# Splitting attention's normalised rows on GpSimd and turning them by one DMA per batch

**Trace summary.** One profiled execution on the slowest core, in us unless ns is written; L12 is line 12 of the kernel. 1 busy time (PEld: TensorE's weight loads), 2 busy tenths in 40 slices (PEclk: granted clock), 3 DMA queues, 4 the chain that ended last, 5 costly groups with the idle time before them and its releaser, 6 DMA issues.

```text
span 1663.0 us, 42374 instructions
## 1 busy us (share of the span) xinstructions
PE 1530.9 (92%) x14774; PEld 1112.8 (67%) x14777; DVE 1053.8 (63%) x1856; ACT 837.1 (50%) x1257; POOL 898.9 (54%) x1123
## 2 busy tenths in 40 slices
PE   3689999999999999977888889999999999999996
PEld 2345555555555555533777778888888888888885
DVE  7568888888888888867377877753333333333332
ACT  1266666666666666655232235534444444444442
POOL 2145555555555555544114667737666666666652
PEclk9699999999999999988699999999999999999999
DMA  2333333333333333353956744346655566556652
GB/s 82 96 90 90 116 116 107 105 112 107 105 113 105 101 110 113 96 124 77 197 162 179 196 113 101 96 110 106 99 103 100 98 102 104 97 99 104 99 81 36
DMA packets 283849, 180.76 MB, mean 109 GB/s; under 512 B 161201, under 2 KB 274353, under 8 KB 283698
## 3 DMA queue, kind: packets, MB, share of 16 engines
q1 hardware_dynamic: 244914, 130.39, 30.4%
q0 software_dynamic: 30208, 35.81, 14.1%
q10 hardware_dynamic: 8576, 12.58, 2.3%
HBM read 84.04 MB, written 60.30 MB: 87 GB/s over the span
## 4 chain that ended last, share of the span: by engine, by line
PE 69%; DVE 10%; DMA 7%; SPq 5%; issue 3%; ACT 3%; POOL 3%; DVEq 0%; POOLq 0%; ACTq 0%
PE bank L1571 20%; PE pair_s L1845 14%; PE bank L1706 7%; PE bank L1845 7%; PE pair_t L1845 7%; PE pair_s L1633 4%; SPq L440 3%; PE pair_t L1680 3%; PE bank L1741 3%; DMA qk_d<-qkl 2%; ACT prob L876 2%; DVE early L1494 1%; PE pair_s L1653 1%; POOL prob L683 1%; PE bank L1722 1%
## 5 line engine op out<-in xcount | busy, mean ns | idle before, releaser
L876 ACT ACTIVATE prob<-pair_t 128x1024 f32<-128x1024 f32 x320 | 327.7, 1024 | 231.0 <-PE pair_t L1680 226.1
L683 POOL TENSOR_SCALAR_AFFINE_SELECT prob<-prob 128x256 f32<-128x256 f32 (+1 forms) x448 | 199.3, 459 | 332.2 <-ACT prob L876 327.7
L803 POOL DMA_INDIRECT out_x<-ysb,tok_rows x136 | 218.8, 1609 | 166.2 <-ACT ysb L1011 115.5
L985 ACT CAST early<-early 128x512 f16<-128x512 f32 (+1 forms) x208 | 125.3, 602 | 336.7 <-DVE early L1494 336.7
L1500 DVE TENSOR_TENSOR early<-early 128x512 f16<-128x512 f32 (+1 forms) x208 | 139.8, 672 | 141.5 <-ACT early L985 141.5
L1494 DVE SCALAR_TENSOR_TENSOR early<-pair_s,h_s,sg 128x512 f32<-128x512 f32 (+1 forms) x104 | 75.9, 730 | 236.9 <-PE pair_s L1845 233.7
L1571 PE MATMUL bank<-wbuf,early 128*128 x1632 | 190.3, 273 | 5.2 <-issue 3.8
L1845 PE MATMUL pair_s<-xt,wbuf 128*128 128x256 f16 (+1 forms) x1728 | 193.9, 267 | 0.1
L765 POOL DMA_INDIRECT tok_d<-tok_w,dest_i x128 | 136.6, 1067 | 104.2 <-DVE dest_i L1420 52.8
L1706 PE MATMUL bank<-prob,v_op 128*32 128x512 f32 (+3 forms) x2048 | 181.0, 448 | 5.2 <-POOL prob L683 5.2
L1151 DVE TENSOR_REDUCE mx<-pair_s 128x2 f32<-128x1024 f32 x128 | 156.8, 1225 | 44.3 <-PE pair_s L1653 42.7
(11 more groups left out here) (274 smaller groups left out, 2751.0 us busy)
## 6 DMA issues: line engine op xcount, KB each, us to landing
q_op<-qk_d SPq DMA_DIRECT2D x192, 64.0 KB, 2.6
k_op<-qk_d SPq DMA_DIRECT2D x192, 64.0 KB, 2.7
x_in<-in_L_attn_x SPq DMA_DIRECT2D x16, 512.0 KB, 4.1
qk_d<-qkh SPq DMA_DIRECT2D x32, 256.0 KB, 2.2
qk_d<-qkl SPq DMA_DIRECT2D x32, 256.0 KB, 2.6
xres<-in_L_attn_x SPq DMA_DIRECT2D x16, 512.0 KB, 4.7
x_d<-x SPq DMA_DIRECT2D x32, 256.0 KB, 2.2
xhl_d<-xhl SPq DMA_DIRECT2D x32, 256.0 KB, 2.6
```

Source lines behind the costliest of these rows:

```text
L683: last = nc.gpsimd.affine_select(out=v, in_=v, compare_op=ALU.is_ge, fill=0.0, base=0, pattern=[[0, v.shape[1]], [1, P]], channel_multipli ...
L803: pool.indirect_dma_start(out=out, out_offset=bass.IndirectOffsetOnAxis(ap=tok_rows[:, k, 0:1], axis=0), in_=ysb[:, k % ROWS_AHEAD], in_of ...
L876: nc.scalar.activation(prob[:, half, u].rearrange("p a n -> p (a n)"), pair_t[:].rearrange("p a n -> p (a n)"), ACT.Exp, scale=exp_by).the ...
```

**Old kernel.**

| what | value |
| --- | --- |
| median of 3 runs (lowest to highest) | 1665.31 us (1664.85 to 1670.92) |
| profiled execution, its span | 1663.0 us |
| busy over the span: PE, DVE, ACT, POOL | 1530.9, 1053.8, 837.1, 898.9 us |
| the stretch 600 to 640 us: PE, DVE, ACT, POOL busy | 38.53, 34.62, 27.90, 22.29 us |
| the stretch 400 to 440 us: the same | 37.86, 33.92, 25.85, 20.77 us |
| weight loads of the scores waiting for DVE's maxima (L1151), 100 to 700 us | 51.2 us, 69 times |
| ACT's exponentials waiting for PE's second scores, 100 to 700 us | 173.9 us, 193 times |
| split of the turned rows, mean of one: ACT cast, DVE subtraction | 0.58, 0.69 us |
| GpSimd on 128x512: cast to 16 bits, subtraction to 16 bits, mean of one | 0.61, 1.16 us |
| granted TensorE clock, 140 us to 700 us | 1.00 |

**Reference program.**

```python
x = x + attn(layernorm(x), W_attn, b_attn, W_proj, b_proj)
# in attn, with T = 512, C = 256, H = 16, hd = 16:
qkv = x @ W_attn + b_attn
q, k, v = jnp.split(qkv, 3, axis=2)      # q and k are then rotated by head index
att = softmax(where(causal, einsum('bhqd,bhkd->bhqk', q, k) / sqrt(hd), -inf))
y = einsum('bhqk,bhkd->bhqd', att, v)
return y @ W_proj + b_proj
# then: x = x + moe(x), top 2 of 8 experts and a shared one
```

**Change tried.** GpSimd splits the normalised rows in two fp16 parts, a tile of 128 rows at a time, and one transposing DMA per batch, from SBUF to SBUF, writes all columns to `xn_t`. The transposes on TensorE and the two splits from PSUM are gone. The weights' parts are fp16, the values' third is scaled like the other two, and the copy of the values multiplies the scale back.

```diff
@@ sizes and tiles
-        wah = sb_a("wah", [P, 2, 3 * C], F32R)
-        wal = sb_a("wal", [P, 2, 3 * C], F32R)
+        wah = sb_a("wah", [P, 2, 3 * C], F16)
+        wal = sb_a("wal", [P, 2, 3 * C], F16)
...
-        xh = sb_a("xh", [P, 2, T], F32R)
-        xl = sb_a("xl", [P, 2, T], F32R)
+        xn_hl = sb_a("xn_hl", [P, NT, 2 * C], F16)
+        xn_t = sb_a("xn_t", [P, NT * 2 * CC, P], F16)
@@ slots (group, unit) of a batch
-        XN_T, XN_HIGH, XN_LOW = ((0, 1), (0, 2)), ((0, 1), (0, 2)), ((0, 1), (0, 3))
+        XN_SPLIT, XN_COLUMNS = ((2, 4), (3, 0), (3, 1), (3, 2)), (3, 3)
...
-        NORMALISE = ((2, 2), (2, 3), (2, 3), (3, 3))
+        NORMALISE = ((2, 2), (2, 3), (2, 4), (3, 0))
@@ SyncE
+            def xn_columns(n):
+
+                sp.wait_ge(S["xnl_done"], NT * (n + 1))
+                sp.sem_inc(S["sp_passed"], 1)
+                if some(n):
+                    sp.wait_ge(S["qk_in"], 4 * n)
+                    sp.wait_ge(S["v_in"], 2 * n)
+                    sp.sem_inc(S["sp_passed"], 1)
+                sp.dma_start_transpose(xn_t[:], xn_hl[:].rearrange("p t n -> p (t n)")).then_inc(S["xn_cols"], 16)
...
+            xn_columns(0)
             sp.wait_ge(S["k_filled"], 1)
             for j in range(2):
                 store_qk(0, 0, j)
                 for third in range(3):
                     for a in range(2):
                         load_qk(0, 0, j, third, a)
+            xn_columns(1)
...
+                        if nxt2 and (g, s) == XN_COLUMNS:
+                            xn_columns(b + 2)
@@ GpSimd
+            def xn_split(n, t):
+
+                pool.wait_ge(S["xn_done"], NT * n + t + 1)
+                pool.sem_inc(S["pool_passed"], 1)
+                if t == 0 and some(n):
+                    pool.wait_ge(S["xn_cols"], 16 * n)
+                    pool.sem_inc(S["pool_passed"], 1)
+                high = xn_hl[:, t, 0:C]
+                nc.gpsimd.tensor_copy(high, xn[:, t]).then_inc(S["xnh_done"], 1)
+                pool.wait_ge(S["xnh_done"], NT * n + t + 1)
+                nc.gpsimd.tensor_tensor(xn_hl[:, t, C:], xn[:, t], high, ALU.subtract).then_inc(S["xnl_done"], 1)
...
             input_rstd(0)
+            for t in range(NT):
+                xn_split(0, t)
...
             input_rstd(1)
+            for t in range(NT):
+                xn_split(1, t)
...
+                            for t in range(NT):
+                                if (g, s) == XN_SPLIT[t]:
+                                    xn_split(b + 2, t)
@@ ScalarE
-            def xn_high(n, c, src=ps_q):
-                act.wait_ge(S["xnT_in"], 2 * n + c + 1)
-                if some(4 * n):
-                    act.wait_ge(S["qk_in"], 4 * n)
-                nc.scalar.copy(xh[:, c, :], src[:]).then_inc(S["xh_done"], 1)
@@ VectorE
-            def xn_low(n, c, src=ps_q):
-                dve.wait_ge(S["xh_done"], 2 * n + c + 1)
-                nc.vector.tensor_tensor(xl[:, c, :], src[:], xh[:, c, :].bitcast(F32),
-                                        ALU.subtract).then_inc(S["xl_done"], 1)
...
-                    last = nc.vector.tensor_tensor(
-                        v_op[:, par, 2 * j + t, :, 0:HD],
-                        src[:, 256 * t:256 * t + 256].rearrange("p (h d) -> p h d", d=HD),
-                        bvb[:].rearrange("p (h d) -> p h d", d=HD), ALU.add)
+                    last = nc.vector.scalar_tensor_tensor(
+                        out=v_op[:, par, 2 * j + t, :, 0:HD],
+                        in0=src[:, 256 * t:256 * t + 256].rearrange("p (h d) -> p h d", d=HD), scalar=v_scale[:],
+                        in1=bvb[:].rearrange("p (h d) -> p h d", d=HD), op0=ALU.mult, op1=ALU.add)
...
-                for s in range(2):
+                for s in range(3):
                     w_s = wa[:, :, 256 * s:256 * s + 256]
                     last = nc.vector.tensor_scalar(w_s, w_s, qk_scale[:, s:s + 1], None, ALU.mult)
@@ TensorE
-            def transpose_xn(n, c, out=None):
-
-                pe.wait_ge(S["xn_done"], n + 1)
...
-                for t in range(NT):
-                    last = nc.tensor.transpose(out[:, P * t:P * (t + 1)], xn[:, t, P * c:P * (c + 1)], ident[:])
-                last.then_inc(S["xnT_in"], 1)
+            def columns(part, c):
+
+                return xn_t[:].rearrange("p (t a c) n -> p a c t n", a=2, c=CC)[:, part, c]
...
             def project_qk(n, i, out=None):
-                if out is not None or i == 0:
-                    pe.wait_ge(S["xl_done"], 2 * n + 2)
+                if out is not None:
+                    pe.wait_ge(S["xn_cols"], 16)
+                elif i == 0:
+                    pe.wait_ge(S["xn_cols"], 16 * n + 16)
+                    pe.wait_ge(S["qkl_done" if n == 1 else "qkf_done"], 4 * n)
...
                 products(out[:], [((wah[:, c, col:col + P], wal[:, c, col:col + P]),
-                                    (xh[:, c, :], xl[:, c, :])) for c in range(2)]).then_inc(S["qk_in"], 1)
+                                    (columns(0, c), columns(1, c))) for c in range(2)]).then_inc(S["qk_in"], 1)
...
-                                [((xh[:, c, tok], xl[:, c, tok]),
+                                [((xn_t[:, at + c, :], xn_t[:, at + CC + c, :]),
                                   (wah[:, c, 2 * C:], wal[:, c, 2 * C:])) for c in range(2)])
```

More of the change, by code:

```diff
@@ L137, in build @@
         shared_raw = early[:, 0:SLOT // 2]
-        wah = sb_a("wah", [P, 2, 3 * C], F32R)
-        wal = sb_a("wal", [P, 2, 3 * C], F32R)
+        wah = sb_a("wah", [P, 2, 3 * C], F16)
+        wal = sb_a("wal", [P, 2, 3 * C], F16)
         wp = sb_a("wp", [P, 2, C], F32)
         bcol = sb_a("bcol", [P, 4], F32)
[L142 to L145, removed]
+        qk_max = sb_a("qk_max", [P, 3], F32)
+        qk_top = sb_a("qk_top", [P, 3], F32)
+        qk_inv = sb_a("qk_inv", [P, 3], F32)
+        qk_scale = sb_a("qk_scale", [P, 3], F32)
+        v_scale = sb_a("v_scale", [P, 1], F32)
         exp_scale = sb_a("exp_scale", [P, 1], F32)
@@ L247, in build @@
                  "pool_const attn_w qk_topped biascols scales_done "
-                 "xn_done shift_done xnT_in xh_done xl_done qk_in qkf_done qkh_done qkl_done v_in v_done "
+                 "xn_done shift_done xnh_done xnl_done xn_cols qk_in qkf_done qkh_done qkl_done v_in v_done "
                  "s_in max_done m_in m_done mrow_in t_in exp_done sel_done pv_in o_done "
@@ L265, in build @@
         xhl_stored = [S["xhl_out0"], S["xhl_out1"]]
-        XN_BANK, QK_BANK, V_BANK = (ps_q, ps_y), (ps_s[0], ps_s[1], ps_o, ps_q), ps_t
+        QK_BANK, V_BANK = (ps_s[0], ps_s[1], ps_o, ps_q), ps_t
         LOADS_AT, FIRST_AT, SCALE_AT, SECOND_AT = 2, 8, 17, 18
@@ L484, in body @@
                 if nxt2:
-                    sp.wait_ge(S["xn_done"], b + 1)
+                    sp.wait_ge(S["xn_done"], NT * (b + 1))
                     sp.sem_inc(S["sp_passed"], 1)
@@ L522, in logit_columns @@
                 if q == 0:
-                    sp.wait_ge(S["xn_done"], NB)
+                    sp.wait_ge(S["xn_done"], NT * NB)
                     sp.wait_ge(S["stats_taken"], NB)
                 elif q == 2:
-                    sp.wait_ge(S["xnT_in"], 2 * NB)
+                    sp.wait_ge(S["xnl_done"], NT * NB)
                 elif q in (3, 4):
@@ L827, in normalise @@
                     act.wait_ge(S["shift_done"], n + 1)
[L828 to L833, removed]
-            def xn_high(n, c, src=ps_q):
-                act.wait_ge(S["xnT_in"], 2 * n + c + 1)
-                if some(4 * n):
-                    act.wait_ge(S["qk_in"], 4 * n)
-                nc.scalar.copy(xh[:, c, :], src[:]).then_inc(S["xh_done"], 1)
+                    if some(n):
+                        act.wait_ge(S["xnl_done"], NT * n)
+                nc.scalar.activation(xn[:, t], x_in[:, par, t], ACT.Identity, bias=shift[:, t:t + 1],
+                                     scale=rstd[:, t:t + 1]).then_inc(S["xn_done"], 1)
             def qk_rows(n, i, src=ps_q):
@@ L857, in prologue @@
                     normalise(0, 0, t)
-                for c in range(2):
-                    xn_high(0, c, XN_BANK[c])
                 act.wait_ge(S["scales_done"], 2)
@@ L922, in body @@
                         if nxt:
-                            for c in range(2):
-                                if (g, s) == XN_HIGH[c]:
-                                    xn_high(b + 1, c)
                             for i in range(4):
@@ L1034, in stats @@
                     if some(n):
-                        dve.wait_ge(S["xn_done"], n)
+                        dve.wait_ge(S["xn_done"], NT * n)
                 for t in (2 * j, 2 * j + 1):
@@ L1113, in prologue @@
                                                in1=qk_top[:, 1:2], op0=ALU.mult, op1=ALU.mult)
-                for s in range(2):
+                nc.vector.tensor_scalar(v_scale[:], qk_top[:, 2:3], 1.0 / 16, None, ALU.mult)
+                for s in range(3):
```

(23 more changed lines are left out.)

**Forecast.** TensorE was taken to bound the attention stage, busy 37 to 39 us of every 40. From 1665 us, 24 us saved in 15 batches and 2 us lost in the start gave 1643 us, range 1629 to 1659.

**Outcome.** The edit cost 0.55% of the run time.

| | before | after |
| --- | --- | --- |
| median of 8 runs each | 1665.49 us | 1673.8 us |
| lowest to highest | 1663.39 to 1670.92 | 1670.41 to 1681.58 |
| ratio to before | | 1.0055, 95% interval 1.0035 to 1.0075 |
| profiled execution's span | 1663.0 us | 1672.1 us |
| first scores of batch 0 on TensorE | 47.1 us | 53.3 us |

What follows compares the result with a forecast made beforehand.

Steps and rivals of the forecast that it cites:

- runs beside the scaling of the weights: In the start, the chain through GpSimd and the transposing DMA was to run beside the scaling, with no loss counted for it.
- The 2 us: In the start, batch 1's columns are issued behind twelve loads, forecast to lose 2 us.
- What TensorE is relieved of: In attention, TensorE loses about 1.0 us of transposes and 0.8 us of weight loads, 1.8 us per batch.
- The part by the weight load: In the projections, 2-byte weights hide a load that shows as 0.11 us, 0.8 us for about seven groups.
- That the freed time comes off the batch: In attention, 1.6 of the 1.8 us freed on TensorE was to be kept per batch, 24 us in 15 batches.
- about 42: In the attention stage, the prediction took one batch to last about 42 us.
- this floor: In slots where row maxima set the pace, removed transposes give nothing; 1.8 us per batch was lowered to 1.6.
- hides mostly: In the batches, about 3.6 us of added GpSimd work each was to hide mostly, GpSimd being busy half the time.
- The transposing DMA: On SyncE's queue, 2.1 us to issue and 4.9 to land, with about 10 us before its columns are needed.
- the strongest rival: In every batch, slow DMA issue from SBUF makes the maxima's row 3 us late: 1683 us; slower overall had chance 0.08.

**Why the prediction was wrong.**

The forecast was 1643 us, 22 us faster; the kernel took 1673.8 us, 8.3 us slower than before (ratio 1.0055). Times of other kernels below carry their ratio to the kernel before as taken beside them (1662.98 or 1663.66 us), and differences in us are worked out from the ratios.

**The main cause of the measured outcome** is the start. GpSimd now splits batch 0's rows there, and the all-reduce of the weights' maxima, on which the scaling of the weights waits, moved from 21.90 to 29.35 us. Before, 5.96 us between GpSimd's last tensor_tensor and the all-reduce lay under VectorE's work; now 5.82 us of idle time follow the splits, for nothing that the profile shows. With batch 0 alone turned and split in the old way the all-reduce started at 22.66 us and the kernel took 1666.03 us (ratio 1.0015), so 6.7 us of the 8.3 hang on it (3 to 10 by the intervals; 4.7 us show at the first scores of the trace). The prediction said that this chain "runs beside the scaling of the weights" and priced the start at 2 us for batch 1's late columns. That step failed: GpSimd lies in the scaling itself, by its all-reduce. The 2 us were right: TensorE waited 2.02 us for those columns. Putting the all-reduce ahead of the splits did not help (1675.64 us, ratio 1.0063), since 6.87 us of idle time then stood between the all-reduce and the first subtraction. The Trainium skill ("GPSIMD Engine Reference", section "Instruction dispatch") says that the first call of a freshly loaded routine on GpSimd costs a load of code of about 6 us that the profile shows as no instruction. The traces agree with that in size, with 5.82 and 6.87 us of idle time and no instruction in it; that a load of code fills this time is not shown.

**What TensorE is relieved of** was right in size: 1.8 us per batch forecast, and with batches of nearly equal length TensorE idles 3.37 us where it idled 1.50. The part by the weight load (0.8 us forecast) was right too, and it is the part that pays: with 16-bit parts alone a batch took 43.52 us instead of 44.19, and the kernel 1654.32 us (ratio 0.9942), 9.6 us less.

**That the freed time comes off the batch** (1.6 of the 1.8 us kept, 24 us in all) is the step that failed most: it is 24 us of the 31 between forecast and measurement. Nothing came off: a batch took 44.19 us before (the prediction had about 42) and 44.26 us after. Four things took it back.

- The row maxima. The slot of the first transposes was at 1.80 us and stayed there, with 0.52 us of waiting where there was 0.08. The prediction named this floor and gave it only 0.2 us.
- The chain that stores q and k and loads them again, with a length of its own. Its last load is issued 17 us into the batch before and after, and TensorE, ahead by 0.7 us there, met it: the slot before the second half's scores rose from 3.01 to 3.28 us. The prediction did not have it, since it cost TensorE only 0.9 us in 600 before. The splits and the transposing DMA taken out, the wait stayed; with four of the twelve loads taken out as well, the kernel fell from 1667.33 us (ratio 1.0024) to 1651.59 us (0.9931).
- A moved normalisation. ScalarE's third normalisation went from ahead of an exponential to behind it, so GpSimd's addition to the residual rows now runs beside a small instruction of VectorE, which takes 0.66 us instead of 0.17 and delays the next row maxima. Against the kernel with 16-bit parts alone the first two slots of the last group are 0.25 and 0.20 us longer, and they stay so with the added work taken out. The prediction did not look at this. The rows show it; no run moves the normalisation alone.
- The added work. Without the splits on GpSimd and the transposing DMA in the batches the kernel took 1667.33 us (ratio 1.0024), 5 us less than the change. The prediction said that the work on GpSimd "hides mostly" because GpSimd is busy half the time. A split takes 0.40 + 0.67 = 1.07 us per tile, 4.3 us per batch where 3.6 were forecast, in the same queue as the masks that TensorE's mix waits for, and TensorE's wait for them rose from 3.1 to 8.4 us in 600 (3.8 without the added work).

The transposing DMA was sized rightly (1.97 us to issue and 4.3 to land, against 2.1 and 4.9), and the strongest rival, its issue from SBUF being slow, did not happen. With eight transposes gone from TensorE and nothing added, the kernel with 16-bit parts went from 1654.32 us (ratio 0.9942) to 1665.87 us (1.0005). That does not price the transposes: in that run VectorE's and GpSimd's subtractions slowed each other, and the store of q and k was issued 0.44 us later for it. What the transposes are worth is open. So is what the moved normalisation costs by itself, and which link of the store and reload of q and k limits it.

**What to carry to other kernels.**

An engine that is busy 97% of a stretch is not the only limit there: before counting its freed time, look at each slot for the next chain (here a loop of scores and maxima at 1.80 us, and a store and reload through a queue that ends 17 us into a batch), and ask how far ahead the engine may run before it meets that chain. In a start, follow every engine that gets new work to its next instruction on the critical path, and look for idle time of it that another engine's work now hides. When a change joins several parts, time the one that adds no work alone: here it was the whole gain.

**What the runs showed of the hardware.**

- GpSimd idles 5.82 us before an all-reduce that follows a tensor_tensor, and 6.87 us before a tensor_tensor that follows an all-reduce: the cost shows on the change in either direction. A memset, a cast or a select right behind the all-reduce came without it.
- VectorE and GpSimd can slow each other when both work from SBUF. A 128x512 subtraction with both operands in SBUF took 0.94 us beside one of GpSimd, which took 1.60, against 0.68 and 1.16, 14 times out of 14. Beside a select of GpSimd alone it took 0.68, also 14 times, so it matters what GpSimd does. A tiny instruction can be hit as well: in slot (3,0) of the kernel after, VectorE's timeline has

```profile
359.25 0.67 DVE L1211 TENSOR_SCALAR mvb<-mvb 128x2 f32<-128x2 f32 x1
359.83 1.21 DVE L1165 TENSOR_REDUCE mx<-pair_s 128x2 f32<-128x1024 f32 x1
```

while GpSimd's has

```profile
...
359.17 0.73 POOL L741 TENSOR_TENSOR xres<-xres,bpb 128x256 f32<-128x256 f32 x1
...
```

  Before, the same two came one after the other, and VectorE's took 0.17 us:

```profile
...
350.82 0.17 DVE L1197 TENSOR_SCALAR mvb<-mvb 128x2 f32<-128x2 f32 x1
...
```

  The Trainium skill ("GPSIMD Engine Reference", section "Specifications") has GpSimd's SBUF interfaces shared with VectorE, with contention where VectorE is in a two-port mode or has two SBUF inputs; the trace of the subtraction with two SBUF inputs agrees, at 0.94 against 0.68 us.
- A load of weights of 128 columns took 98 ns in 2 bytes and 188 ns in 4 bytes, and only the latter showed, as 0.11 us ahead of the second product of a group.
- Most DMA issues of SyncE take 0.43 us, but one now and then takes 1.3 to 2.2 us, in every kernel here (k_op: median 0.426, at most 2.205 us before). Why is open. Where one falls into the chain of the q and k loads, the loads behind it come later: in the kernel after a load issued at 337.39 us took 1.59 us, and the next was issued at 339.02.
